# Expert stages of a token tower: output products of two units made together, four buffers for the gated values

## The chip, the cores and the metric

The kernel runs on one core of one Trainium2 chip. The metric is device microseconds of one execution. The kernel before takes 8912.52 us in the median of three runs (8905.99 to 8913.33).

## The reference, cut to what matters

The whole program is a tower of four layers over 16384 tokens with 64 features each, held in fp32: an embedding, then in each layer an attention and a mixture of experts, each added to the running sum `h`. What matters here are the mixtures. For each expert a token goes through a first layer of 128 hidden values, an activation, and an output layer back to 64 features; the results are summed with a gate per token and expert, of which at most two are not zero. All experts are computed for all tokens.

```
for ei in range(NUM_EXPERTS):
    g = jnp.where(topk_i == ei, w, 0.0).sum(-1)
    hh = jax.nn.gelu(x @ W1[ei] + b1[ei], approximate=False)
    out = out + g[..., None] * (hh @ W2[ei] + b2[ei])
```

Three of the four mixtures have this form: `expa` (8 experts), `expb` (8) and `expc` (4). The fourth, `expd` (16 experts), has two first layers, `silu(x @ w1) * (x @ w2)`, and is called gated in the code.

## The kernel before, in words

One function, `experts` (line 609), makes all four stages. Tokens are split into 16 blocks of 1024 (`NB`), and a block is computed as two halves of 512 (`U`) that lie on the upper and lower 64 partitions. A unit `u` is one expert `e` in one block `i`; the units run block by block, expert by expert, 128 of them in `expa` and `expb` and 64 in `expc`.

For one unit TensorE makes three products, each as matmuls over the two halves that run side by side in the array:

- `first(u)` (line 679): the first layer into `hp`, of which there are two buffers; fp32 weights take two matmuls per half, so there are four. The stationary tile is 64 x 128.
- `gate(u)` (line 697): a product with a 0/1 matrix `pick` that spreads the unit's gates over 128 partitions, into the one buffer `gp`. It waits until VectorE has made `hid` of the unit before (`hid_full`), which has then read `gp`.
- `out(u)` (line 711): the output layer, from `hid` into `yp`, accumulated over the experts of a block. It has four matmuls with a stationary tile of 128 x 64. At the first expert of a block it is preceded by six bf16 matmuls that add the biases (line 709), and it waits until the `yp` of the last block was copied out (`y_moved`).

ScalarE makes the activation of `hp` into `act_out` (line 759). VectorE multiplies `act_out` with `gp` into `hid` (line 794); it waits for `act_done`, `gp_full` and for a free buffer of `hid` (`hid_used`, which `out` counts). Per block ScalarE also copies `yp` to `yT` (`move_y`, line 749): it stands in ScalarE's order after the activation of the next block's first unit and waits for the last `out` of the old block. TensorE turns `yT` back (`turn_back`, line 720) in the block's third unit, and VectorE adds the result to `h` (line 782).

Each engine works through its own instructions in the order in which they are written, so the order of calls in the loop over `u` is TensorE's order. In the stages without a second first layer it is `gate(u)`, `first(u + 1)`, `out(u - 1)`, and in every block's third unit `turn_back`. There is no planner, and no work of the DMA queues inside the loop.

Of the kernel before, what the change touches and what calls it, by code (L numbers as in the profile page):

```python
# [15 lines left out]
ALU = mybir.AluOpType  # L16
# [26 lines left out]
def chain(eng, sem, i=0, per=0, base=0):  # L43

    n = [0]

    def link(ins):
        n[0] += 1  # L50
        ins.then_inc(sem, 1)
        eng.wait_ge(sem, base + i * per + n[0])

    link.count = n
    return link
# [553 lines left out]
def experts(nc, g, name, W1, W2, b1=None, b2=None, Wg=None, target=None):  # L609

    E, _, F = W1.shape
    U = 512
    NB = TOKENS // (2 * U)
    NU = NB * E
    gated = Wg is not None
    SLOTS = 1 if gated else 2
    halves = [slice(0, D), slice(D, P)]
    with Stage(nc, name) as st:
        w1 = st.sb("w", [P, E, F])
        wg = st.sb("wg", [P, E, F]) if gated else None  # L620
        w2 = st.sb("w2", [F, E, D])
        if not gated:
            b1s, b2f, rest = st.sb("b1", [F, E]), st.sb("b2f", [P, D]), st.sb("b2rest", [P, D])
            b2s = [st.sb(f"b2p{n}", [P, D], BF16) for n in range(3)]
        act_out = st.sb("act_out", [F, 2, 2, U])
        hid = st.sb("hid", [F, 2, 2, U])
        pick = st.sb("pick", [P, E, P], BF16)
        yT = st.sb("yT", [P, U])
        hp = [st.ps(f"hp{s}", [F, 2, U]) for s in range(SLOTS)]
# [1 line left out]
        gp = st.ps("gp", [F, 2, U])  # L631
        yp = st.ps("yp", [P, U])
        yt = st.ps("yt", [P, U])
        loaded, cleared, picked, own = st.sem("loaded"), st.sem("cleared"), st.sem("picked"), st.sem("vec_own")
        hp_full, h2_full, gp_full, act_done, product_ready, hid_full, hid_used = (
            st.sem(n) for n in ("hp_full", "h2_full", "gp_full", "act_done", "product_ready", "hid_full", "hid_used"))
# [3 lines left out]
        with nc.Block() as block:  # L640
            @block.sync
            def _(sp):
                for half in halves:
                    sp.dma_start(w1[half], W1.rearrange("e d f -> d e f")).then_inc(loaded, 16)  # L644
                if gated:
                    for half in halves:
                        sp.dma_start(wg[half], Wg.rearrange("e d f -> d e f")).then_inc(loaded, 16)  # L647
                sp.dma_start(w2[:], W2.rearrange("e f d -> f e d")).then_inc(loaded, 16)
                if not gated:
                    with nc.allow_non_contiguous_dma(reason="small bias, turned"):  # L650
                        sp.dma_start(b1s[:], b1.rearrange("e f -> f e")).then_inc(loaded, 16)
                    sp.wait_ge(cleared, 2)
                    for base in (0, D):
                        for n in range(3):
                            sp.dma_start(b2f[base + n * E:base + (n + 1) * E, :], b2).then_inc(loaded, 16)
# [13 lines left out]
            @block.tensor  # L669
            def _(pe):  # L670
                pe.wait_ge(loaded, 16 * LOADS)
                pe.wait_ge(picked, 6)
                if not gated:
                    pe.wait_ge(b2_ready, 3)

                def hidden(u, w, bank):
                    i, e = divmod(u, E)
                    for odd, half in enumerate(halves):
                        m = nc.tensor.matmul(bank[:, odd, :], w[half, e, :], g.XT[half, i * U:(i + 1) * U], start=True, stop=True)  # L679
                    return m  # L680

                def first(u):
                    if u >= SLOTS:
                        pe.wait_ge(act_done, u - SLOTS + 1)
                    hidden(u, w1, hp[u % SLOTS]).then_inc(hp_full, 1)

                def second(u):
                    if u:
                        pe.wait_ge(product_ready, u)
                    hidden(u, wg, h2).then_inc(h2_full, 1)  # L690

                def gate(u):
                    i, e = divmod(u, E)
                    if u:
                        pe.wait_ge(hid_full, u)
                    for odd, half in enumerate(halves):
                        m = nc.tensor.matmul(gp[:, odd, :], pick[half, e, :], g.GT[half, i * U:(i + 1) * U], start=True, stop=True)  # L697
                    m.then_inc(gp_full, 1)

                def out(u):  # L700
                    i, e = divmod(u, E)
                    pe.wait_ge(hid_full, u + 1)
                    if e == 0:
                        if i:
                            pe.wait_ge(y_moved, i)
                        if not gated:
                            for n, b in enumerate(b2s):
                                for half in halves:
                                    nc.tensor.matmul(yp[half, :], b[half, :], g.GT[half, i * U:(i + 1) * U], start=n == 0, stop=False)
                    for odd, half in enumerate(halves):  # L710
                        m = nc.tensor.matmul(yp[half, :], w2[:, e, :], hid[:, u % 2, odd, :],  # L711
                                             start=e == 0 and gated, stop=e == E - 1)
                    m.then_inc(hid_used, 1)

                def turn_back(i):
                    pe.wait_ge(y_moved, i + 1)
                    if i:
                        pe.wait_ge(y_added, i)
                    for j in range(4):
                        m = nc.tensor.transpose(yt[:, j * P:(j + 1) * P], yT[:, j * P:(j + 1) * P], g.ident[:])  # L720
                    m.then_inc(y_turned, 1)

                first(0)
                if gated:
                    second(0)
                for u in range(NU):
                    gate(u)
                    if gated and u:
                        out(u - 1)
                    if u + 1 < NU:  # L730
                        first(u + 1)
                        if gated:
                            second(u + 1)
                    if not gated and u:
                        out(u - 1)
                    if u % E == 2 and u > E:
                        turn_back(u // E - 1)
                out(NU - 1)
                turn_back(NB - 1)

# [23 lines left out]
            @block.vector  # L764
            def _(v):
                link = chain(v, own)
                if not gated:
                    nc.vector.memset(b2f[:], 0.0).then_inc(cleared, 1)
                v.wait_ge(loaded, 16 * LOADS)
                if not gated:  # L770
                    nc.vector.tensor_copy(b2s[0][:], b2f[:]).then_inc(b2_ready, 1)
                    v.wait_ge(b2_ready, 1)
                    link(nc.vector.tensor_tensor(rest[:], b2f[:], b2s[0][:], ALU.subtract))
                    nc.vector.tensor_copy(b2s[1][:], rest[:]).then_inc(b2_ready, 1)
                    v.wait_ge(b2_ready, 2)
                    link(nc.vector.tensor_tensor(rest[:], rest[:], b2s[1][:], ALU.subtract))
                    nc.vector.tensor_copy(b2s[2][:], rest[:]).then_inc(b2_ready, 1)

                def add(i):
                    v.wait_ge(y_turned, i + 1)  # L780
                    h = target[:, 8 * i:8 * i + 8, :].rearrange("p t d -> p (t d)")
                    nc.vector.tensor_tensor(h, h, yt[:], ALU.add).then_inc(y_added, 1)  # L782

                for u in range(NU):
                    i, e = divmod(u, E)
                    v.wait_ge(act_done, u + 1)
                    if gated:
                        v.wait_ge(h2_full, u + 1)  # L788
                        nc.vector.tensor_tensor(act_out[:, u % 2], act_out[:, u % 2], h2[:], ALU.mult).then_inc(product_ready, 1)  # L789
                        v.wait_ge(product_ready, u + 1)  # L790
                    v.wait_ge(gp_full, u + 1)
                    if u >= 2:
                        v.wait_ge(hid_used, u - 1)
                    nc.vector.tensor_tensor(hid[:, u % 2], act_out[:, u % 2], gp[:], ALU.mult).then_inc(hid_full, 1)  # L794
                    if e == 3 and i:
                        add(i - 1)
                add(NB - 1)
# [1102 lines left out]
def ffn1(nc, g, I):  # L1900

    layernorm(nc, g, "ln_f1", g.H, keep=g.X, transposed=True, packed=True)
    route_sequences(nc, g, "routb", I["L1_ffn_Wr"], I["L1_ffn_br"], 8)
    experts(nc, g, "expb", I["L1_ffn_W1"], I["L1_ffn_W2"], I["L1_ffn_b1"], I["L1_ffn_b2"], target=g.X)
    layernorm(nc, g, "ln_out1", g.X, I["L1_ffn_gamma"], I["L1_ffn_beta"], add=g.H)
# [795 lines left out]
```

## Time and profile before

| | |
|---|---|
| median of three runs | 8912.52 us |
| profiled execution, its own time | 8918.33 us |
| its span, first to last instruction | 8916.6 us |
| TensorE matmul busy | 4162.8 us (47%), 36761 matmuls |
| VectorE busy | 4570.9 us (51%) |
| ScalarE busy | 2373.8 us (27%) |
| GpSimd busy | 2515.8 us (28%) |
| mean granted TensorE clock | 0.711 of 2.4 GHz |

The shares are means over a chain of stages, each with limits of its own; no engine is busy throughout. The stages that the change touches are short parts of the span: `expa` from about 588 to 899 us, `expb` from 1584 to 1895 and `expc` from 7344 to 7511. Everything before and after them is separated from them by a barrier. In the rows below, PE is TensorE's matmuls, PEld its weight loads, DVE VectorE, ACT ScalarE and POOL GpSimd; a name such as `expa_hid<-expa_act_out,expa_gp` is the tile written and the tiles read; "x4" is the number of instructions merged in the row, whose time then runs from the first one's start to the last one's end; what stands in brackets is the idle time of the engine before the row, and what ended it. The recorded time of a matmul holds its way through the array, so matmuls that follow each other overlap in the records.

### The profile page before, as it was taken

The numbers are of one execution on the slowest core, as the hardware profiler recorded it, in microseconds if no ns is written. First come the engines' busy times: TensorE is split into PE (matmuls) and PEld (weight loads), VectorE is DVE, ScalarE is ACT, GpSimd is POOL, SyncE is SP. The second block draws the span as 40 slices with busy tenths as digits, with TensorE's granted clock in tenths as the row PEclk, the third lists the DMA queues.
The fourth block names the chain that finished last, engine by engine and source line by source line (L and its number), as shares of the span: only waits on it lengthen the run. The fifth ranks groups of instructions, "written<-read, shape, count | busy, mean of one in ns | idle before, by whom it ended". The sixth has DMA issues, their size and how long they took to land. (4 is left out here: it accounts for less than half of the span.)

```text
span 8916.6 us, 95201 instructions
## 1 busy us (share of the span) xinstructions
PE 4162.8 (47%) x36761; PEld 2388.0 (27%) x36761; DVE 4570.9 (51%) x7595; ACT 2373.8 (27%) x3321; POOL 2515.8 (28%) x2403
## 2 busy tenths in 40 slices
PE   4759796958999601651000000000000007968998
PEld 3632464215666401541000000000000002852332
DVE  7655677477888787990111111111111235666776
ACT  3524343425666400970000000000000003212332
POOL 0000000000000000006777777777777550000000
PEclk7869898978999855555555555555555558978999
DMA  0000000000000000000111010101011000000000
GB/s 3 2 4 1 4 3 2 4 10 13 2 2 2 11 0 0 0 4 27 17 17 18 16 20 16 19 16 20 16 19 16 18 9 1 3 2 12 1 1 19
DMA packets 126997, 81.83 MB, mean 9 GB/s; under 512 B 72498, under 2 KB 120787, under 8 KB 125203
## 3 DMA queue, kind: packets, MB, share of 16 engines
q0 software_dynamic: 73856, 22.98, 2.7%
q1 hardware_dynamic: 52750, 53.11, 2.0%
q8 instruction: 273, 4.47, 0.2%
q14 instruction: 106, 0.87, 0.0%
q10 hardware_dynamic: 12, 0.39, 0.0%
HBM read 35.33 MB, written 35.74 MB: 8 GB/s over the span
## 5 line engine op out<-in xcount | busy, mean ns | idle before, releaser
L2379 POOL DMA_INDIRECT X<-gat_node_table,edges_idx x2048 | 2167.6, 1058 | 676.6 <-issue 671.5
L569 PE MATMUL gates_gt<-identb,GT 128*128 128x128 bf16 x64 | 7.8, 311 | 3288.1 <-DVE GT L560 3287.5
L569 PEld LDWEIGHTS gates_gt<-identb,GT 128*128 128x128 bf16 x64 | 6.3, 142 | 3289.5 <-DVE GT L560 3287.6
L2388 ACT ACTIVATE edges_diff<-edges_diff 128x512 f32<-128x512 f32 x32 | 20.1, 629 | 2805.2 <-issue 2805.2
L2403 DVE COPY edges_idx<-X 128x64 int32 (+1 forms) x32 | 6.6, 209 | 1460.5 <-DMA X<-gat_node_table,edges_idx 1460.4
L2102 POOL IOTA runs_iota<- 128x2048 bf16 x1 | 1.9, 1922 | 1539.2 <-POOLq L82 1539.2
L2329 DVE TENSOR_TENSOR_SCAN GT<-edges_decay,GT,edges_addend 128x64 f32<-128x64 f32 x640 | 213.1, 378 | 397.2 <-issue 323.8
L789 DVE TENSOR_TENSOR expd_act_out<-expd_act_out,expd_h 128x1024 f32<-128x1024 f32 x256 | 312.6, 1221 | 202.0 <-ACT expd_act_out L757 201.9
L1189 ACT ACTIVATE GT<-attc_sc,attc_nm 128x256 f32<-128x256 f32 x1024 | 399.7, 480 | 28.3 <-DVE attc_nm L1255 28.3
L757 ACT ACTIVATE expd_act_out<-expd_hp 128x1024 f32<-128x1024 f32 x256 | 262.2, 1024 | 526.0 <-PE expd_hp L679 525.9
L2137 ACT CAST GT<-X 128x2048 bf16 (+1 forms) x256 | 363.1, 1468 | 40.9 <-DVEq L2161 37.3
L1254 DVE TENSOR_REDUCE attc_mx<-attc_sc 128x4 f32<-128x1024 f32 x256 | 313.4, 1224 | 102.7 <-PE attc_sc L1112 102.7
L1203 ACT ACTIVATE GT<-attc_sct 128x1024 f32<-128x1024 f32 x256 | 262.2, 1024 | 327.6 <-PE attc_sct L1123 327.6
L794 DVE TENSOR_TENSOR expd_hid<-expd_act_out,expd_gp 128x1024 f32<-128x1024 f32 x256 | 312.5, 1221 | 8.8
L1112 PE MATMUL attc_sc<-XT,attc_tT 64*128 64x256 f32 x2048 | 296.3, 408 | 41.9 <-ACT GT L1189 41.7
L1259 DVE TENSOR_REDUCE attc_rs<-GT 128x4 f32<-128x1024 f32 x256 | 310.3, 1212 | 1.2 <-ACT GT L1189 1.2
L2122 PE MATMUL runs_count<-GT 128*128 128x128 bf16 x2048 | 238.7, 309 | 136.8 <-DVE GT L2171 136.8
L679 PE MATMUL expd_hp<-XT,expd_w 64*128 64x512 f32 x1024 | 290.0, 643 | 18.5 <-DMA expd_w<-in_L_ffn_w_dram 18.0
L1133 PE MATMUL attc_op<-GT,attc_xB 128*64 128x256 f32 x2048 | 277.5, 391 | 5.5
L711 PE MATMUL expd_yp<-expd_hid,expd_w 128*64 128x512 f32 x1024 | 276.1, 618 | 1.6 <-DVE expd_hid L794 1.6
L1123 PE MATMUL attc_sct<-attc_tT,XT 64*128 64x256 f32 x2048 | 267.3, 378 | 1.4 <-DMA attc_tT<-attc_rT 1.0
L679 PE MATMUL expd_h<-XT,expd_wg 64*128 64x512 f32 x1024 | 263.4, 591 | 0.2 <-DVE expd_act_out L789 0.2
(696 smaller groups left out, 9855.4 us busy)
## 6 DMA issues: line engine op xcount, KB each, us to landing
X<-gat_node_table,edges_idx POOLq DMA_INDIRECT x2048
gat_states<-GT SPq DMA_DIRECT2D x32, 768.0 KB
gat_starts<-nodes_zeros SPq DMA_DIRECT2D x4, 1088.0 KB
attb_q<-attb_rows SPq DMA_DIRECT2D x256, 2.0 KB
XT<-XT SPq DMA_DIRECT2D x8, 512.0 KB
edges_starts<-gat_starts SPq DMA_DIRECT2D x32, 128.0 KB
out_dram<-H SPq DMA_DIRECT2D x4, 1024.0 KB
attc_tT<-attc_rT SPq DMA_DIRECT2D x128, 4.0 KB
```

The source lines that it names most:

```text
L679: m = nc.tensor.matmul(bank[:, odd, :], w[half, e, :], g.XT[half, i * U:(i + 1) * U], start=True, stop=True)
L711: m = nc.tensor.matmul(yp[half, :], w2[:, e, :], hid[:, u % 2, odd, :], start=e == 0 and gated, stop=e == E - 1)
L789: nc.vector.tensor_tensor(act_out[:, u % 2], act_out[:, u % 2], h2[:], ALU.mult).then_inc(product_ready, 1)
L794: nc.vector.tensor_tensor(hid[:, u % 2], act_out[:, u % 2], gp[:], ALU.mult).then_inc(hid_full, 1)
L1112: m = nc.tensor.matmul(sc[(0, 1, 1, 0)[hp]][:, n, a * S:(a + 1) * S], tT[half, b % NB, hp, a * P:(a + 1) * P], x(b, half), start=True, sto ...
L1123: m = nc.tensor.matmul(sct[:, n, j * S:(j + 1) * S], x(b, half)[:, j * P:(j + 1) * P], tT[half, b % NB, hp, :], start=True, stop=True)
L1133: m = nc.tensor.matmul(op[half, 0:S], xB[:, b % NB, j, (2 * hp + n) * D:(2 * hp + n + 1) * D], probT[:, hp % 2, n, j, :], start=hp + j == ...
L1189: m = nc.scalar.activation(prob[:, hp % 2, n, a, :], sc[(0, 1, 1, 0)[hp]][:, n, a * S:(a + 1) * S], ACT.Exp, bias=nm[:, b % 2, n, hp, a:a ...
L1254: link(vec.tensor_reduce(best, sc[(0, 1, 1, 0)[hp]][:].rearrange("p n (a s) -> p n a s", s=S), AX.X, ALU.max))
L1259: vec.reduce_sum(rs[:, b % 2, :, hp, :], prob[:, hp % 2], AX.X).then_inc(totaled, 1)
L2137: m = nc.scalar.copy(spread[:, k, side, :n], bc(values[:, ds((2 * i + k) * COLS, n)], 2, P))
L2379: nc.gpsimd.indirect_dma_start(out=rows[:, k, c, :], out_offset=None, in_=q.t_table, in_offset=bass.IndirectOffsetOnAxis(ap=idx[:, k, c:c ...
```

## The change

In the stages without a second first layer, `out` is no longer called in each unit. In every even unit from the second on, `out(u - 2)` and `out(u - 1)` are called one after the other at the place where `out(u - 1)` stood; in odd units nothing is called there. After the loop `out(NU - 2)` and `out(NU - 1)` follow. `hid` gets four buffers instead of two in these stages (`HB`), and VectorE's wait for a free one and the index in `out` go by `HB`. The gated stage keeps its order and its two buffers.

```
-        hid = st.sb("hid", [F, 2, 2, U])
+        HB = 2 if gated else 4
+        hid = st.sb("hid", [F, HB, 2, U])
...
-                        m = nc.tensor.matmul(yp[half, :], w2[:, e, :], hid[:, u % 2, odd, :],
+                        m = nc.tensor.matmul(yp[half, :], w2[:, e, :], hid[:, u % HB, odd, :],
...
-                    if not gated and u:
+                    if not gated and u and u % 2 == 0:
+                        out(u - 2)
                         out(u - 1)
                     if u % E == 2 and u > E:
                         turn_back(u // E - 1)
+                if not gated:
+                    out(NU - 2)
                 out(NU - 1)
                 turn_back(NB - 1)
...
-                    if u >= 2:
-                        v.wait_ge(hid_used, u - 1)
-                    nc.vector.tensor_tensor(hid[:, u % 2], act_out[:, u % 2], gp[:], ALU.mult).then_inc(hid_full, 1)
+                    if u >= HB:
+                        v.wait_ge(hid_used, u - HB + 1)
+                    nc.vector.tensor_tensor(hid[:, u % HB], act_out[:, u % 2], gp[:], ALU.mult).then_inc(hid_full, 1)
```

## Rows read from the trace of the kernel before

**Rows 1.** waits in expa, 610 to 880 us: engine, waiting line <- releaser: total, times, longest

```profile
DVE expa_hid L794 <- PE expa_gp L697: 90.8, 100, 1.6
PEld expa_gp L697 <- DVE expa_hid L794: 82.2, 100, 0.9
```

**Rows 2.** windows: stretch, busy us of PE, PEld, DVE, ACT, POOL, PEclk, DMA

```profile
610.00:880.00 270.00, 269.94 (x1286) 77.22 (x1282) 147.60 (x128) 131.76 (x129) 0.00 (x0) 1.00 0.00 1
```

**Rows 3.** timeline of one unit of expa: start, us, engine, line, operation

```profile
702.24 0.39 PE L697 MATMUL expa_gp<-GT,expa_pick 64*128 64x512 bf16 x2
...
702.47 1.02 PE L679 MATMUL expa_hp<-XT,expa_w 64*128 64x512 f32 x4
702.73 1.22 DVE L794 TENSOR_TENSOR expa_hid<-expa_act_out,expa_gp 128x1024 f32<-128x1024 f32 x1 [0.97 <-PE expa_gp L697]
...
703.42 1.08 PE L711 MATMUL expa_yp<-expa_hid,expa_w 128*64 128x512 f32 x4
703.54 1.11 ACT L759 ACTIVATE expa_act_out<-expa_hp,expa_b 128x1024 f32<-128x1024 f32 x1 [1.08 <-PE expa_hp L679]
...
704.43 0.39 PE L697 MATMUL expa_gp<-GT,expa_pick 64*128 64x512 bf16 x2
```

**Rows 4.** tiles expa_hp and expa_yp: ns min/median/max of one matmul

```profile
L679 PE MATMUL expa_hp<-XT,expa_w x512: 589/589/1219, 588.4 to 892.3; 64*128 64x512 f32 x171
...
L711 PE MATMUL expa_yp<-expa_hid,expa_w x512: 592/618/644, 597.8 to 896.1; 128*64 128x512 f32 x171
```

**Rows 5.** timeline of a block change in expa

```profile
725.56 0.39 PE L697 MATMUL expa_gp<-GT,expa_pick 64*128 64x512 bf16 x2
...
727.75 0.39 PE L697 MATMUL expa_gp<-GT,expa_pick 64*128 64x512 bf16 x2
...
727.87 0.59 ACT L749 COPY expa_yT<-expa_yp 128x512 f32<-128x512 f32 x1 [2.08 <-PE expa_yp L711]
...
728.35 2.12 ACT L759 ACTIVATE expa_act_out<-expa_hp,expa_b 128x1024 f32<-128x1024 f32 x2
...
728.93 0.84 PE L709 MATMUL expa_yp<-GT,expa_b2p 64*64 64x512 bf16 x6
729.50 1.22 DVE L794 TENSOR_TENSOR expa_hid<-expa_act_out,expa_gp 128x1024 f32<-128x1024 f32 x1 [2.23 <-ACT expa_act_out L759]
...
729.69 1.08 PE L711 MATMUL expa_yp<-expa_hid,expa_w 128*64 128x512 f32 x4
...
730.78 0.39 PE L697 MATMUL expa_gp<-GT,expa_pick 64*128 64x512 bf16 x2
...
732.96 0.66 PE L720 MATMUL expa_yt<-ident,expa_yT 128*128 128x128 f32 x4
...
733.55 0.39 PE L697 MATMUL expa_gp<-GT,expa_pick 64*128 64x512 bf16 x2
```

**Rows 6.** timeline of expc, TensorE: the same gate, one block apart

```profile
7410.68 0.39 PE L697 MATMUL expc_gp<-GT,expc_pick 64*128 64x512 bf16 x2
...
7420.86 0.39 PE L697 MATMUL expc_gp<-GT,expc_pick 64*128 64x512 bf16 x2
```

**Rows 7.** windows at the starts of expb and expc

```profile
1587.40:1590.80 3.40, 1.39 (x8) 0.40 (x6) 1.63 (x2) 2.17 (x3) 0.00 (x0) 1.00 0.00 0
1590.80:1594.20 3.40, 3.40 (x12) 0.66 (x10) 0.81 (x1) 1.11 (x1) 0.00 (x0) 0.50 0.00 0
7350.20:7353.20 3.00, 2.96 (x17) 0.85 (x18) 1.22 (x1) 1.11 (x1) 0.00 (x0) 1.00 0.02 5
```

**Rows 8.** timeline of the second and third gates of expb, then expc

```profile
1589.89 0.39 PE L697 MATMUL expb_gp<-GT,expb_pick 64*128 64x512 bf16 x2 [2.01 <-DVE expb_hid L794]
...
1594.44 0.39 PE L697 MATMUL expb_gp<-GT,expb_pick 64*128 64x512 bf16 x2
...
7350.24 0.39 PE L697 MATMUL expc_gp<-GT,expc_pick 64*128 64x512 bf16 x2 [1.67 <-DVE expc_hid L794]
...
7353.20 0.39 PE L697 MATMUL expc_gp<-GT,expc_pick 64*128 64x512 bf16 x2
```

## The prediction, made before the changed kernel was run

> **What bounds the kernel now.** I read the waits of one expert stage first, then the busy time by stretch, then the order in time of one unit and of one block change. The change touches only the three expert stages with one first layer (`expa` and `expb` with 128 units each, `expc` with 64; the gated stage `expd` keeps its order and its two buffers), so only those are taken apart. In the waits the reader sees that VectorE waits for TensorE before each `hid` (90.8 us of the 270 us read), and that the gate products' weight load waited for VectorE's `hid` [rows 1]. That second wait does not show who sets the pace; the stretch does: TensorE is busy 269.94 of 270.00 us at full clock [rows 2]. One unit in time [rows 3]: gate at 702.24, first layer at 702.47 (+0.23), output product at 703.42 (+1.18), next gate at 704.43 (+2.19). So a unit is 2.19 us of TensorE without a hole. VectorE starts `hid` 0.49 us after the gate and needs 1.22, so `hid` is over at +1.71, 0.48 us before the next gate wants it (there is one `gp`, and the gate of u+1 may overwrite it only when `hid` of u has read it). That slack of 0.48 us exists because the output product of u-1, 1.01 us long, stands between two gates.
>
> **What the change does to a pair of units.** In an odd unit the output product is gone from that place; the next even unit carries two. I follow both.
>
> Even unit (gate, first layer, two output products). The two products are eight matmuls of one shape, in four concurrent pairs instead of two. A following pair of first-layer matmuls starts 1.02 - 0.59 = 0.43 us after the one before it [rows 3, 4]. For output products the last pair ends 1.08 - 0.64 = 0.44 us after the first [rows 3, 4], so I add 2 x 0.43 = 0.86: the even unit is 2.19 + 0.86 = 3.05 us. The other end is their own start to start, 1.08 - 0.59 = 0.49: +0.12 us a pair, 160 pairs, +19 us; I take 0.43 because consecutive pairs keep one shape, and the end distance is what counts. `hid` of the even unit waits for its own ScalarE pass: first layer of u issued at +0.23 in the odd unit, ScalarE starts 1.07 after that and takes 1.11 [rows 3], so 2.41 after the odd gate, i.e. 0.64 after the even gate at an odd unit of 1.77 (below); it ends 1.9 us after the even gate, before 3.05. No wait there.
>
> Odd unit (gate, first layer, next gate). TensorE's own work is 0.23 + 1.02 = 1.25 us, and it then stands before the next gate, which waits for `hid`: 0.49 + 1.22 + the release. The release is read where it is tight now: `hid` from 729.50 ends at 730.72, the gate starts at 730.78, 0.06 us [rows 5]. So the odd unit is 0.49 + 1.22 + 0.06 = 1.77 us, of which 0.52 us TensorE is idle. Everything of TensorE's queue is behind that gate: the first layer of u+2 and both output products that are ready.
>
> A pair is 3.05 + 1.77 = 4.82 us against 2 x 2.19 = 4.38: +0.44. The saving is in there: without the wait the odd unit would be about 1.09 (0.23 and two pairs of 0.43), the pair 4.14, 0.24 less than now, because one change from the first layer's shape (64*128) to the output's (128*64) and back is gone per pair. The wait gives back 0.68 of it.
>
> The rows price that change of shape at 2.19 - 1.09 - 0.86 = 0.24 us per pair. The Trainium skill says in "TensorEngine Tiling (Array Packing)", section Key Properties, that changing the tiling mode drains the engine, and in "TensorE: Matmul & The Clock Gate", section Step-by-step, that a drain is about 128 cycles; an estimate by those two pages would be 2 x 53 ns = 0.11 us per pair and the result some 20 us slower than by the rows; the rows decide.
>
> **What it does at a block change** (every 8 units, in `expc` every 4). ScalarE copies `yp` out in unit 8i, after the last output product of the old block, and ScalarE's pass of unit 8i+1 is queued behind that copy. Now [rows 5]: gate of 8i at 725.56, copy at 727.87 (+2.31), next pass at 728.35 (+0.48), its `hid` at 729.50 (+1.15), over at 730.72, next gate at 730.78. That is +5.22 after the gate of 8i and hits TensorE by 0.06 us only, because the bias products (728.93 to 729.69, 0.76 us) and an output product stand in unit 8i+1. With the change the output product that the copy waits for ends 0.86 later, so `hid` of 8i+1 ends at 5.16 + 0.86 = 6.02 and the next gate stands at 6.08, while the bias products and both outputs have moved behind that gate. Unit 8i is 3.05, so unit 8i+1 lasts 6.08 - 3.05 = 3.03, of which TensorE works 1.25 and is idle 1.78. Unit 8i+2 then holds bias products (0.76), two outputs and the turn back (732.96 to 733.55, 0.59): 3.05 + 0.76 + 0.59 = 4.40.
>
> **The sum.** A block of eight after: 3.05 + 3.03 + 4.40, then three odd and two even units, 3 x 1.77 + 2 x 3.05 = 11.41; together 21.89. Before: 2.19 (725.56 to 727.75), 3.03 (to 730.78), 2.77 (to 733.55) and 5 x 2.19 = 18.94 [rows 5]. +2.95 a block, 14 inner blocks, 41.3. The first block has no copy and no turn back, its unit 0 is the same: four odd units at -0.42, three even ones at +0.86, +0.9. The last unit of a stage has the same order in both kernels, so the last block is 2.95 + 0.42 = +3.4. `expa` and `expb`: 45.6 each. `expc`, four units a block: 3.05 + 3.03 + 4.40 + 1.77 = 12.25 against 10.18 [rows 6], +2.07 x 14 = 29.0, first block 0, last +2.5: 31.5. Sum 45.6 + 45.6 + 31.5 = 122.7 us. On the profiled execution's 8918.33 that is 9041; it stood 5.8 us above the median of the three runs, so 8912.5 + 122.7 = **9035 us**. The four buffers of `hid` cost nothing: the wait for `hid_used` is for a unit four back, and its output product ran in an even unit before. Semaphore counts stay. No DMA, SP or POOL instruction moves.
>
> **The clock.** The sum stands at full clock. TensorE now idles 0.52 us per odd unit and 1.78 us at each of 15 + 15 + 15 block changes. What that does is bounded by the starts of two stages. In `expb` TensorE stood 2.01 us before the second gate [rows 8]; the clock was at the full 2.4 GHz in the stretch that holds this idle time and at half, 1.2 GHz, in the stretch that followed [rows 7], and gate to gate took 4.55 us. In `expc` it stood 1.67 us and the same work ran at full clock in 2.96 us [rows 7, 8]. So a fall of the clock costs 4.55 - 2.96 = 1.6 us, and 1.78 us lies between the two, nearer to the one that cost nothing. Bounds 0 and 45 x 1.6 = 72 us; I take 0 and keep the rest as a rival. For 0.52 us no row shows a fall.
>
> **The rivals.**
> A. The forecast: the gate's wait binds in each odd unit and each block change, full clock. 9035 us (9022 to 9056, the upper end with 0.49 for the added matmul pairs).
> B. The same, and the granted clock falls at a good part of the block changes. For it: 2.01 us in `expb`. Against it: 1.67 us in `expc`. At half of the 45 changes 36 us: 9071 us (9050 to 9107). The Trainium skill, "TensorE: Matmul & The Clock Gate", section A second HAM failure mode, tells of short idle times between groups of matmuls, from cycling PSUM banks, that made the clock swing; it speaks for B, and these rows bear it out once and not the other time.
> C. Faster: the shape change is saved and the wait does not bind. Place: the gate after an odd unit; price: -0.24 us for 160 pairs, 8874 us. It decides once `hid` is over 1.33 us after its gate (4.38 - 3.05) instead of 1.77. For it: TensorE has no hole today [rows 2]. Against it: 0.49 + 1.22 are the same in every unit read, and neither number is touched.
> D. The change does not alter the time: the saved shape changes just pay for the wait, 8912 us. It needs a saving of 0.68 us a pair where rows give 0.24.
>
> **Chances.** A 0.55, B 0.39, C 0.03, D 0.03. A difference under 0.2% (18 us) can't be told from none. So faster 0.03, same 0.03, slower 0.94. The predicted time is A's. The range takes all of A, and B up to two thirds of the block changes (48 us): 9020 to 9085.
>
> **What would show it.** In the waits, the gate's wait for `hid` grows in number of real holes: TensorE's busy time per 270 us falls from all of it to about 0.85 of it ((21.89 - 3 x 0.52 - 1.78) / 21.89). In time: gates alternate 1.77 and 3.05 us apart; after a block's first unit 3.03 with 1.78 idle, then 4.40. Matmul pairs of the output inside an even unit 0.43 apart. `expd` is unchanged. The prediction is wrong if gates are under 1.5 us apart in odd units, if the even unit is longer than 3.17, or if cold stretches stand in the stages elsewhere than at the starts.

## The result and the profile after

The changed kernel takes 9030.6 us in the median of six runs (9024.1 to 9032.8), the kernel before 8912.9 us in the six runs beside it: a ratio of 1.0132, 95% interval 1.0119 to 1.0145, that is 118 us slower, of a forecast 123. Its profiled execution spans 9020.5 us.

TensorE had no hole, that is no stretch in which it does nothing, in these 270 us of the kernel before [rows 2]. In the same window it is now busy 229.05 us, 0.85 of the time, still at full clock (first fence). The second fence is TensorE's own list of waits in that stretch; the kernel before has no row in that list at all (columns: engine, waiting line, releaser, us in total, times, longest).

```profile
610.00:880.00 270.00, 229.05 (x1112) 71.49 (x1114) 128.63 (x113) 115.51 (x112) 0.00 (x0) 1.00 0.00 1
```

```profile
PE expa_gp L698 <- DVE expa_hid L798: 41.4, 50, 1.8
```

The 41.4 us of waits are the 41 us that TensorE's busy time lost, and all of them stand ahead of the gate matmuls (line 698 now), for VectorE's `hid` (line 798). The weight load of the same gate shows 82.7 us in 50 waits, against 82.2 us in 100 before [rows 1]: that row hardly moves, and before the change it stood there while TensorE multiplied 269.94 of 270.00 us. So here the wait of the weight load says nothing of the pace; the wait of the matmul does.

One pair of units of the changed kernel in order of time (start, duration, engine, line, operation; "x8" are the two output products):

```profile
724.57 0.39 PE L698 MATMUL expa_gp<-GT,expa_pick 64*128 64x512 bf16 x2 [0.88 <-DVE expa_hid L798]
...
725.06 1.22 DVE L798 TENSOR_TENSOR expa_hid<-expa_act_out,expa_gp 128x1024 f32<-128x1024 f32 x1 [0.55 <-PE expa_gp L698]
...
725.75 1.94 PE L712 MATMUL expa_yp<-expa_hid,expa_w 128*64 128x512 f32 x8
...
727.62 0.39 PE L698 MATMUL expa_gp<-GT,expa_pick 64*128 64x512 bf16 x2
...
727.84 1.02 PE L680 MATMUL expa_hp<-XT,expa_w 64*128 64x512 f32 x4
728.11 1.22 DVE L798 TENSOR_TENSOR expa_hid<-expa_act_out,expa_gp 128x1024 f32<-128x1024 f32 x1 [1.82 <-PE expa_gp L698]
...
729.38 0.39 PE L698 MATMUL expa_gp<-GT,expa_pick 64*128 64x512 bf16 x2 [0.52 <-DVE expa_hid L798]
```

The gate of the even unit at 724.57, of the odd unit at 727.62, of the next even unit at 729.38: 3.05 and 1.76 us where [rows 3] has 2.19 each time. (The 0.88 us in the first row belong to the unit before it, the one odd unit of `expa`'s inner part that took 2.13 us: its `hid` started 0.84 us after the gate instead of 0.49, and why is open.) In the odd unit VectorE's `hid` ends at 728.11 + 1.22 = 729.33 and the gate follows 0.05 us later, after 0.52 us in which TensorE did nothing. In the even unit 8 matmuls take 1.94 us where 4 took 1.08, so the two added pairs cost 0.43 each.

The block change that answers to [rows 5]:

```profile
732.43 0.39 PE L698 MATMUL expa_gp<-GT,expa_pick 64*128 64x512 bf16 x2
...
732.55 0.58 ACT L753 COPY expa_yT<-expa_yp 128x512 f32<-128x512 f32 x1 [2.52 <-PE expa_yp L712]
...
733.03 2.12 ACT L763 ACTIVATE expa_act_out<-expa_hp,expa_b 128x1024 f32<-128x1024 f32 x2
734.18 1.22 DVE L798 TENSOR_TENSOR expa_hid<-expa_act_out,expa_gp 128x1024 f32<-128x1024 f32 x1 [2.90 <-ACT expa_act_out L763]
735.46 0.39 PE L698 MATMUL expa_gp<-GT,expa_pick 64*128 64x512 bf16 x2 [1.78 <-DVE expa_hid L798]
...
737.40 1.94 PE L712 MATMUL expa_yp<-expa_hid,expa_w 128*64 128x512 f32 x8
...
739.27 0.65 PE L721 MATMUL expa_yt<-ident,expa_yT 128*128 128x128 f32 x4
...
739.86 0.39 PE L698 MATMUL expa_gp<-GT,expa_pick 64*128 64x512 bf16 x2
```

The copy starts 0.12 us after the gate of unit 8i+1 at 732.43, as before, but that gate itself comes 0.86 us later behind the gate of unit 8i (3.05 instead of 2.19). The activation behind it, `hid` and the next gate follow one on the other; TensorE stands 1.78 us, the unit lasts 3.03, the next one 739.86 - 735.46 = 4.40.

Stage by stage, from the start of the first first-layer matmul to the end of the last turn back, in the profiled executions (worked out from the first and last starts and durations in the trace):

| stage | before, us | after, us | difference | forecast |
|---|---|---|---|---|
| `expa` | 309.7 | 355.1 | +45.4 | +45.6 |
| `expb` | 309.7 | 354.5 | +44.8 | +45.6 |
| `expc` | 168.0 | 201.0 | +33.0 | +31.5 |
| `expd`, not changed | 821.2 | 821.2 | 0.0 | 0 |

The three make 123.2 us. The two spans differ by 103.9 only: what lies ahead of `expa` was 15 us shorter in this execution (its first matmul at 573.5 us against 588.4), and the stretches between and behind the three stages were another 4 us shorter. The start of `expa` lies between 573 and 591 us in the profiles of all the kernels below, whatever is changed behind it, and is no effect of the change.

### The profile page after: what moved, and what is told of

It reads as the page before. It is cut to its first block and busy times, and to the rows that moved or that the text cites. A ratio compares the mean times of both kernels' runs of the same rounds, so it can differ in the third digit from the quotient of the medians.

```text
span 9020.5 us, 95201 instructions
## 1 busy us (share of the span) xinstructions
PE 4126.4 (46%) x36761; PEld 2387.9 (26%) x36761; DVE 4570.8 (51%) x7595; ACT 2373.5 (26%) x3321; POOL 2516.7 (28%) x2403
## 5 line engine op out<-in xcount | busy, mean ns | idle before, releaser
L1116 PE MATMUL attc_sc<-XT,attc_tT 64*128 64x256 f32 x2048 | 296.5, 409 | 41.4 <-ACT GT L1193 41.4
```

Source lines behind the costliest of these rows:

```text
L1116: m = nc.tensor.matmul(sc[(0, 1, 1, 0)[hp]][:, n, a * S:(a + 1) * S], tT[half, b % NB, hp, a * P:(a + 1) * P], x(b, half), start=True, sto ...
```

## The experiments

The theory (W): TensorE stands before a gate until `hid` of an odd unit has read `gp`, and at a block change until ScalarE's late copy has let the next activation through; the saved changes of shape are real but smaller. The first rival (S): the loss is in the run of eight output matmuls, whatever waits around it. The stage sums below are those of the three changed stages, worked out as in the table (before 787.4, after 910.6).

**Only the buffers** (`e1_buffers`): `out(u - 1)` is called in every unit again, and the four buffers stay.

```
-                    if not gated and u and u % 2 == 0:
-                        out(u - 2)
+                    if not gated and u:
                         out(u - 1)
...
-                if not gated:
-                    out(NU - 2)
                 out(NU - 1)
```

> Only the four buffers of hid and their waits, output products called in every unit as before. Theory W (TensorE stands before the gate of each even unit until VectorE's hid of the odd unit is over, and at each block change until ScalarE's copy has let the next activation through): nothing changes, 8913 us, units 2.19 us apart. Rival L (the loss comes from the larger hid: its place, or the four buffers' waits on VectorE): most of the 118 us stay, 8950 to 9030 us.

Measured: 8910.5 against 8913.6 us, ratio 0.9997 (0.9987 to 1.0006); stages 789.0 us, 1.6 more, which lie at the start of `expc`. The four buffers alone cost and gain nothing; rival L is out.

**The copy one unit later** (`e2_copy_later`).

```
-                    if e == 0 and i:
+                    if e == (0 if gated else 1) and i:
                         move_y(i - 1)
```

> The changed kernel with one more edit: ScalarE's copy of the old block's sums stands after the activation of the new block's second unit, not its first. Theory W: unit 8i+1 falls from 3.03 to 1.77 us, the pairs stay at 4.82; 45 block changes x 1.26 = 57 us less than the changed kernel, 8974 us. Rival S (the loss lies in the run of eight output matmuls itself, whatever waits around it): the copy is not on the path, 9031 us.

Measured: 8977.7 us, ratio to before 1.0064 (1.0047 to 1.0080); stages 853.6 us, 57 less than the changed kernel (53 less in the medians). The rows of TensorE at a block change:

```profile
700.86 0.39 PE L698 MATMUL expa_gp<-GT,expa_pick 64*128 64x512 bf16 x2
701.09 1.02 PE L680 MATMUL expa_hp<-XT,expa_w 64*128 64x512 f32 x4
702.63 0.39 PE L698 MATMUL expa_gp<-GT,expa_pick 64*128 64x512 bf16 x2 [0.52 <-DVE expa_hid L798]
```

The second unit of the block is now an odd unit as any other, 1.77 us with a hole of 0.52. Of the 123 us, 57 came from the copy's place; the other 66 are the odd units' waits, less what the saved changes of shape give, and the starts of the stages.

**Both first layers together** (`e3_firsts_together`): the edit of `e2_copy_later`, and the hole in the odd unit filled with work. The first layers of two units follow each other in every odd unit.

```
                 first(0)
                 if gated:
                     second(0)
+                else:
+                    first(1)
...
-                    if u + 1 < NU:
+                    if u + 1 < NU and (gated or u % 2):
                         first(u + 1)
                         if gated:
                             second(u + 1)
+                        else:
+                            first(u + 2)
```

> The output products of two units together as in the changed kernel, the copy later as in the run before, and the first layers of two units together in every odd unit, so that TensorE has 1.9 us of work between any two gates; the same matmuls, the same number of shape changes as in the changed kernel. Theory W: no hole is left, a pair is 4.14 us (odd unit 0.23 + 4 x 0.43 = 1.94, even unit 2.19), a block of eight 4 x 4.14 + 1.35 = 17.9 us against 18.94 before, of four 9.63 against 10.18: 42 us less than before, 8871 us. Rival S: the even unit stays as long as it was measured to be, and the pair does not come under 4.4 us: 8910 us or more.

Measured: 8871.1 us (8866.3 to 8877.3), ratio to before 0.9946 (0.9929 to 0.9963): faster than both kernels, 42 us under the one before and 159 under the changed one; stages 742.6 us. One pair of units on TensorE, from the gate of an even unit to that of the next, and the busy time of a stretch of `expa`:

```profile
684.48 0.38 PE L698 MATMUL expa_gp<-GT,expa_pick 64*128 64x512 bf16 x2
684.78 1.94 PE L712 MATMUL expa_yp<-expa_hid,expa_w 128*64 128x512 f32 x8
686.65 0.39 PE L698 MATMUL expa_gp<-GT,expa_pick 64*128 64x512 bf16 x2
686.88 1.88 PE L680 MATMUL expa_hp<-XT,expa_w 64*128 64x512 f32 x8
688.60 0.38 PE L698 MATMUL expa_gp<-GT,expa_pick 64*128 64x512 bf16 x2
```

```profile
610.00:870.00 260.00, 259.98 (x1312) 88.47 (x1308) 150.76 (x131) 132.19 (x132) 0.00 (x0) 1.00 0.00 1
```

The pair is 688.60 - 684.48 = 4.12 us and TensorE is busy 259.98 of 260.00 us again. The same run of eight output matmuls takes the same 1.94 us as in the changed kernel, and the whole is faster: rival S is out. The pair has one way there and back between the shapes 64*128 and 128*64 where the kernel before had two, so one is worth 4.38 - 4.12 = 0.26 us.

**The same with the copy in its old place** (`e4_firsts_copy_old`): the edits of `e3_firsts_together` without the one in `move_y`.

> The run before with the copy in its old place. Theory W: in unit 8i+1 the activation queued behind the copy ends at 3.9 us after the gate of 8i, the next gate at 5.2 instead of 4.1: 1.1 us at each of 45 block changes, 50 us, 8921 us, so the gain is all given back by the block changes. Rival S: no difference to the run before.

Measured: 8912.3 us, ratio 0.9998 (0.9988 to 1.0008); stages 793.2 us, 50.6 more than with the copy later. The gain is given back at the block changes, as W has it; unit 8i+1 lasts 3.03 us instead of 1.94. In rows (second unit of a block):

```profile
676.23 0.39 PE L698 MATMUL expa_gp<-GT,expa_pick 64*128 64x512 bf16 x2
...
678.00 1.13 PE L680 MATMUL expa_hp<-XT,expa_w 64*128 64x512 f32 x4 [0.52 <-ACT expa_act_out L767]
679.25 0.39 PE L698 MATMUL expa_gp<-GT,expa_pick 64*128 64x512 bf16 x2
```

Here a part of the wait is ahead of the second first layer, which needs the buffer of `hp` that ScalarE's queued activation still reads.

**The copy later in the kernel before** (`e9_before_copy_later`): the edit in `move_y` alone.

> The kernel before with the copy one unit later and nothing else. Theory W: the late copy costs TensorE 0.06 us at a block change of the kernel before, so 3 us at most: 8910 us, no difference that can be measured; then the gain of the version with both first layers together is that of the shape changes alone. Rival (the copy's place is worth something by itself): 8870 to 8900 us.

Measured: 8901.4 against 8909.0 us, ratio 0.9991 (0.9982 to 1.0001); stages 784.3 us, 3.1 less than before, which is the 45 x 0.07 us that unit 8i+1 gives back (2.96 instead of 3.03). The copy's place is worth next to nothing in the kernel before, and 57 us in the changed one.

**A slower VectorE in odd units** (`e5_after_slow`, and the same lines in the kernel before, `e6_before_slow`): one more instruction ahead of `hid` in odd units other than a block's second. It writes a scratch tile that nobody reads.

```
+        scr = st.sb("scr", [P, P])
...
                     v.wait_ge(gp_full, u + 1)
+                    if not gated and e % 2 and e > 1:
+                        nc.vector.tensor_tensor(scr[:], g.ident[:], g.ones[:], ALU.add)
```

> The changed kernel with one VectorE instruction more (128 x 128, about 0.28 us by 1.22 and 0.68 us for 1024 and 512 columns; it writes a scratch tile that nobody reads) between the wait for the gates and hid, in odd units other than a block's second: 48 + 48 + 16 = 112 units. Theory W: the odd unit is bound by 0.49 + 1.22 + 0.06, so each grows by 0.28 us: +31 us, 9062 us. Rival S: VectorE is off the path, 9031 us.

> The same instruction in the same units of the kernel before. Theory W: hid ends 0.48 us before the next gate wants it, the slack takes 0.28 of it up: 8913 us, within 2 us. A rival in which VectorE already sets the pace of the kernel before: +31 us, 8944 us.

Measured: the changed kernel 9053.4 us, 22.8 more than without the instruction (stages 933.8, +23.2). The kernel before 8910.9 against 8910.2 us, ratio 0.9999 (0.9990 to 1.0009). So a delay of `hid` is time lost in the changed kernel and nothing in the one before, which is the slack of 0.48 us seen by itself. The size was off by a quarter: the rows show why (changed kernel, an odd unit).

```profile
682.76 0.29 DVE L798 TENSOR_TENSOR expa_scr<-ident,ones 128x128 f32<-128x128 f32 x1 [1.84 <-PE expa_gp L699]
682.97 1.21 DVE L801 TENSOR_TENSOR expa_hid<-expa_act_out,expa_gp 128x1024 f32<-128x1024 f32 x1
```

The instruction takes 0.29 us, but the next one starts 0.21 us after it: 112 x 0.21 = 23.5 us.

**A longer hole at the block change** (`e7_hole_2_0` and `e8_hole_2_4`): such an instruction ahead of `hid` in the second unit of every block but the first. This asks what of rival B would have happened: the changed kernel ran all 45 block changes with a hole of 1.78 us at full clock (so did the run with slower odd units), and the start of `expb` had shown a fall after 2.01 us [rows 7, 8].

```
+        scr = st.sb("scr", [P, 128])
...
                     v.wait_ge(gp_full, u + 1)
+                    if not gated and e == 1 and i:
+                        nc.vector.tensor_tensor(scr[:], g.XT[:, 0:128], g.XT[:, 0:128], ALU.add)
```

(512 columns instead of 128 in the second.)

> The changed kernel with a VectorE instruction more (128 x 128, result unused) ahead of hid in each block's second unit, where TensorE's hole is 1.78 us. By the run with the slow odd units it adds 0.21 us to the path, so the hole is 1.99 us at 45 block changes. Length theory (a hole of about 2 us ahead of a gate lets the granted clock fall, as at expb's start, where 2.01 us stood before 1.6 us lost): 9031 + 45 x 0.21 + up to 45 x 1.6 = 9040 to 9112, cold stretches within the stages. Rival (what fell there had to do with the idle start of the stage, not with the length of the hole): 9031 + 9 = 9040, full clock after the start.

> The same with 128 x 512: 0.68 us less the 0.08 that overlapped, 0.60 us, so the hole is 2.4 us. Length theory: 9031 + 27 + up to 72 = 9058 to 9130, with more cold stretches than in the run before. Rival: 9058 us at full clock.

Measured: 9096.7 us with a hole of 1.98 us and 9113.7 us with one of 2.38. Windows of the changed kernel over and behind a hole, and of the run with the hole of 1.98 us (the third figure from the end is the granted clock):

```profile
733.00:736.40 3.40, 1.62 (x10) 0.40 (x6) 1.67 (x2) 2.15 (x3) 0.00 (x0) 1.00 0.00 0
736.40:739.80 3.40, 3.40 (x20) 1.15 (x18) 0.77 (x1) 1.11 (x1) 0.00 (x0) 1.00 0.00 0
```

```profile
654.90:658.30 3.40, 1.42 (x10) 0.57 (x8) 1.42 (x2) 2.48 (x3) 0.00 (x0) 1.00 0.00 0
658.30:661.70 3.40, 3.40 (x12) 0.66 (x11) 1.22 (x1) 1.11 (x1) 0.00 (x0) 0.50 0.00 0
```

In the second fence TensorE ran at 1.2 GHz after its hole, in the first at 2.4. The gates of the run with the hole of 1.98 us show the price:

```profile
657.88 0.39 PE L699 MATMUL expa_gp<-GT,expa_pick 64*128 64x512 bf16 x2 [1.98 <-DVE expa_hid L801]
658.11 1.71 PE L681 MATMUL expa_hp<-XT,expa_w 64*128 64x512 f32 x4
...
663.88 0.39 PE L699 MATMUL expa_gp<-GT,expa_pick 64*128 64x512 bf16 x2
```

6.00 us from gate to gate instead of 4.40: 1.60, what the starts of `expb` and `expc` had given. Counting a fall where this unit lasts over 5 us, the clock fell at 14, 13 and 11 of the 15 changes of the three stages with the hole of 1.98 us, and 45 x 0.21 + 38 x 1.6 = 70 us stand against the 66 by which the run is above the changed kernel (68.5 in the stage sums). With 2.38 us it fell at 15, 14 and 7, 36 of 45, at a price of mostly 1.42. The rival (only the start of a stage) is out. The length theory's second half failed: the longer hole did not bring more falls, and with either one the clock fell at some changes and not at others, so the length of the hole alone does not decide. What else does is open, and so is why `expc` has 7 falls here and 11 with the shorter hole.

## Why the prediction came out, and where it missed

- The odd unit, 1.77 us with 0.52 of idle time: measured 1.76 to 1.77 and 0.52. The release of 0.06 us was read at a block change, where it is tight in the kernel before, and it held (0.05 in the odd unit shown). The even unit, 3.05: measured 3.05. The value taken for the added matmul pairs, 0.43 rather than 0.49, was the right end. The TensorE share of 0.85 was met.
- The block change, 3.03 with 1.78 idle and then 4.40: measured the same. `e2_copy_later` shows that this was 57 us of the sum, nearly half, and it came from an engine of which the diff has no line: ScalarE's copy waits for the output products, and an activation is queued behind it.
- The sum: 122.7 forecast, 123.2 in the stages of the profiled executions (an inner block of eight +2.95 and +2.93, forecast +2.95), 118 in the medians, whose interval reaches from 106 to 129 us.
- A step that missed: `expc` was put at +31.5 and took +33.0. The sum let the start of each stage run as before, and said that no row shows a fall of the clock for holes of 0.52 us. Its first block of `expc` was put at 0 and took 1.7 more. Two holes came close together there, 1.67 us, which the kernel before had too [rows 8], and 0.54 us, which is new, and the clock fell behind them (1.2 GHz in the stretch from 7424.5 to 7427.9 us):

```profile
7422.60 0.39 PE L698 MATMUL expc_gp<-GT,expc_pick 64*128 64x512 bf16 x2 [1.67 <-DVE expc_hid L798]
7422.83 1.02 PE L680 MATMUL expc_hp<-XT,expc_w 64*128 64x512 f32 x4
7424.39 0.56 PE L698 MATMUL expc_gp<-GT,expc_pick 64*128 64x512 bf16 x2 [0.54 <-DVE expc_hid L798]
7424.74 1.91 PE L680 MATMUL expc_hp<-XT,expc_w 64*128 64x512 f32 x4
```

  That the new hole brought this fall is not shown: with the buffers alone (`e1_buffers`) the clock fell at `expc`'s start as well, behind one hole of 2.27 us. At the starts of `expa` and `expb` the third unit now takes 5.23 and 5.01 us, at half clock as well (0.50 from 580.9 to 584.1 us and from 1618.4 to 1621.7), but there the kernel before had its second unit at half clock already (4.53 and 4.55 us), so their first blocks took 0.8 and 0.5 us more, of a forecast 0.9. That these two came so near is in this part luck.

- Rival B was set aside because 1.78 us lies nearer to the 1.67 that had cost nothing than to the 2.01 that had cost 1.6 us. The result agrees, at none of 45 changes a fall, but the lower bound was weaker than it was read. In the kernel before, the first layer ahead of `expc`'s 1.67 us took 1.94 us, where it takes 1.02 at full clock, and the granted clock over that hole is 0.84 (a row in order of time, then the window):

```profile
7346.63 1.94 PE L679 MATMUL expc_hp<-XT,expc_w 64*128 64x512 f32 x4
```

```profile
7348.60:7350.20 1.60, 0.00 (x0) 0.00 (x0) 1.22 (x1) 1.34 (x2) 0.00 (x0) 0.84 0.00 0
```

  So the clock rose there within the hole; no row of the kernel before shows a clock that was full ahead of such a hole and stayed so behind it. That 1.78 us left it at 2.4 GHz was in this part luck. The run with 1.98 us fell at 38 changes, so 0.2 us more of hole would have made B the result (that run took 9097 us, above the range given): the margin was thin, and the chance of 0.39 for B not too large. The Trainium skill's "TensorE: Matmul & The Clock Gate", section A second HAM failure mode, tells of such a swing of the clock by short idle times; at its block changes the changed kernel did not show it, the run with the hole of 1.98 us did.
- Rival C's point was right as a place: once TensorE has work between any two gates, the pair is 4.12 us (forecast 4.14) and the stages gain. The change itself did not bring that work; `e3_firsts_together` did.
- The price of a change of shape, 0.24 us a pair by the rows, measured 0.26. The estimate of 0.11 from the drain of the Trainium skill's "TensorEngine Tiling (Array Packing)", section Key Properties, and "TensorE: Matmul & The Clock Gate", section Step-by-step, is under half of it; the measurement decides.
- A sign that showed in another row: the gate's wait was to grow in the waits. In the weight load's row, the one shown ahead of the prediction [rows 1], it stayed at 82 us; it is the matmul's own row that appeared, with 41.4.

## What to carry to other kernels

Work that stands between two steps of a loop may be what hides another engine's latency: before moving it, write down when the wait behind it would be over (here 1.77 us after the gate) and how much work is left in front of that wait (1.25). Merging matmuls of one shape does pay, 0.26 us a pair here, if the hole is filled with other work of the loop instead of left open. And follow what counts on the moved step: a copy on another engine that waits for it takes everything queued behind it along, so its place must move too.

## What the runs showed of the hardware that was not expected

A hole of TensorE of 1.78 us per block left the granted clock at 2.4 GHz at 45 of 45 block changes, in two kernels, and one of 1.98 us let it fall to 1.2 GHz at 38 of 45, for 1.6 us each; a VectorE delay of 0.21 us so cost 1.5 us on average (66 us over 45 changes). A longer hole of 2.38 us did not bring more falls (36 of 45). And two VectorE instructions in a row overlapped by 0.08 us, so that one of 0.29 us added 0.21.
